# Four cores' areas of an image laid as a pinwheel: 129 by 127 pixels each, 137 pairs of blocks in place of 145

### What is the reference?

```python
# _gn: group norm, 32 groups, over the whole image
def reference(x, fft_filter, w_in, w_dw, w_out):   # P = 8
    t = einsum('bchw,oc->bohw', _gn(x), w_in)
    tp = t.reshape(b, hid, hb, P, wb, P)
    tf = rfft2(tp, axes=(3, 5))
    tf = tf * fft_filter[None, :, None, :, None, :]
    tp = irfft2(tf, s=(P, P), axes=(3, 5))
    t = tp.reshape(b, hid, h, w)
    t = conv_general_dilated(t, w_dw, (1, 1), 'SAME', feature_group_count=hid)
    x1, x2 = t[:, :hid // 2], t[:, hid // 2:]
    g = gelu(x1) * x2
    return x + einsum('bchw,oc->bohw', g, w_out)
```

### What was edited?

The four areas of an image are turned by 90 degrees each in place of being mirrored. Each is 129 rows by 127 columns (with one pixel more at its corner, in column 128 of the last row), so that the right rim falls on column 127, which the core's own blocks hold. The 17th pair of each strip is gone, with the "right" product and its evacuation: one such pair is left, for the rightmost block of the bottom row with the block above it. The groups hold 4 pairs each and the last 5: 8 x 16 + 9 = 137 pairs. The last window has 2 rows in place of 1, in its taps, its output products, its sum and its store. The arrays of x and of the output in DRAM have 129 rows a core. The windows stay 128 columns wide.

```diff
--- before.py
+++ after.py
@@ -50,8 +50,10 @@
 MOST = NPAIR + 1
 UNIT = 2
 XRING = 6
-STRIP_PAIRS = PARTS * NPAIR + 1
+STRIP_PAIRS = PARTS * NPAIR
 PAIRS = OWN * STRIP_PAIRS + 2 * NPAIR + 1
+LAST_ROWS = 2
+ROWS = SIDE + 1
 UNITS = -(-PAIRS // UNIT)
 AHEAD = 3
 BXRING = AHEAD + 2
@@ -80,7 +82,7 @@
 
 def has_more(g):
 
-    return g % PARTS == PARTS - 1 or g == GROUPS_X - 1
+    return g == GROUPS_X - 1
 
 
 def pairs_of(g):
@@ -91,9 +93,8 @@
 
 def part_of(n):
 
-    S, q = n // STRIP_PAIRS, n % STRIP_PAIRS
-    p = min(q // NPAIR, (1 if S == OWN else PARTS - 1))
-    return S * PARTS + p, q - p * NPAIR
+    g = min(n // NPAIR, GROUPS_X - 1)
+    return g, n - g * NPAIR
 
 
 
@@ -103,7 +104,7 @@
 FIRST_COLS = 3 * PC // 2
 WINDOWS = ([(0, 1, SR - 1, 0, FIRST_COLS), (0, 1, SR - 1, FIRST_COLS, SIDE - FIRST_COLS)]
            + [(S, 0, SR, 0, SIDE) for S in range(1, OWN - 1)]
-           + [(OWN - 1, 0, SR // 2, 0, SIDE), (OWN - 1, SR // 2, SR // 2, 0, SIDE), (OWN, 0, 1, 0, SIDE)])
+           + [(OWN - 1, 0, SR // 2, 0, SIDE), (OWN - 1, SR // 2, SR // 2, 0, SIDE), (OWN, 0, LAST_ROWS, 0, SIDE)])
 NW = len(WINDOWS)
 
 TENSOR_WINDOWS = (NW - 3, NW - 2, NW - 1)
@@ -169,7 +170,7 @@
 
 def half_rows(w, h):
 
-    mid = win_rows(w) // 2
+    mid = win_rows(w) // 2 if win_rows(w) > LAST_ROWS else 0
     return slice(0, mid) if h == 0 else slice(mid, win_rows(w))
 
 
@@ -378,7 +379,7 @@
 
         def t_whole(S):
 
-            return USE["right", S] + 1
+            return (USE["t", S, PARTS - 1, KT - 1] if S < OWN else USE["right", S]) + 1
 
         def dw_ops(w, k):
 
@@ -416,12 +417,12 @@
             return USE["t", 0, 1, KT - 1] + 1 if w == 0 else t_whole(win_strip(w))
 
 
-        y_last = xt[:, XRING - 1, UNIT - 1].rearrange("p (m c) -> p m c", m=KT)
+        y_last = xt[:, XRING - 1].rearrange("p q c -> p (q c)").rearrange("p (m r c) -> p m r c", m=KT, r=LAST_ROWS)
 
         def y_of(w, m):
 
             if w == NW - 1:
-                return y_last[:, m:m + 1]
+                return y_last[:, m]
             rows, cols = area(w)
             if w == NW - 2:
 
@@ -445,7 +446,7 @@
         def t_bank(S, p, k):
 
             cols = PC if S < OWN else 2 * PC
-            rows = SR if S < OWN else 1
+            rows = SR if S < OWN else LAST_ROWS
             return bank(USE["t", S, p, k])[:, 0:rows * cols].rearrange("p (r c) -> p r c", c=cols)
 
         block = ctx.enter_context(nc.Block())
@@ -544,8 +545,8 @@
 
             pool.wait_ge(stat_ready, KT)
 
-            nc.gpsimd.memset(t_buf[:, :, :, :, 0:1], 0.0).then_inc(zeroed, 1)
-            nc.gpsimd.memset(t_buf[:, 0, :, 1, 1:TW], 0.0).then_inc(zeroed, 1)
+            nc.gpsimd.memset(t_buf[:, :, :, :, 0:TW:TW - 1], 0.0).then_inc(zeroed, 1)
+            nc.gpsimd.memset(t_buf[:, 0, :, 1, 1:TW - 1], 0.0).then_inc(zeroed, 1)
             nc.gpsimd.memset(pool_s[:], 0.0).then_inc(pool_step, 1)
 
             def add_x(w, m):
@@ -683,8 +684,8 @@
                     o = t_bank(S, p, k)
                     if S == OWN:
 
-                        o = o[:, 0, q * 2 * EDGE:(q + 1) * 2 * EDGE].rearrange("p (a c) -> p a c", a=2)
-                        px = by_patch[:, :, 0]
+                        o = o[:, :, q * 2 * EDGE:(q + 1) * 2 * EDGE].rearrange("p r (a c) -> p r a c", a=2)
+                        px = by_patch[:, :, 0:LAST_ROWS].rearrange("f a r c -> f r a c")
                     else:
                         o = o[:, :, q * EDGE:(q + 1) * EDGE]
                         px = dftt_s[:]
@@ -695,11 +696,10 @@
             def inverse_right(S):
 
                 use = USE["right", S]
-                pairs = pairs_of(min((S + 1) * PARTS, GROUPS_X) - 1)
+                pairs = pairs_of(GROUPS_X - 1)
                 wait(pe, emptied, use - O_BANKS + 1)
 
-                px = (by_patch[:, 0, 0, 0:2] if S == OWN
-                      else dftt_s[:].rearrange("f (r c) -> f r c", c=EDGE)[:, :, 0])
+                px = dftt_s[:].rearrange("f (r c) -> f r c", c=EDGE)[:, EDGE - 2:EDGE + LAST_ROWS, 0]
                 for k in range(KT):
                     mm = nc.tensor.matmul(bank(use)[:, k * SR:k * SR + px.shape[1]],
                                           tf[:, pairs[NPAIR] % TFRING, k * P:(k + 1) * P], px,
@@ -804,8 +804,8 @@
 
             def evacuate_inverse(S, p, k):
 
-                done = KT * (S * PARTS + p) + S
-                rows, cols = (1, 2 * PC) if S == OWN else (SR, PC)
+                done = KT * (S * PARTS + p)
+                rows, cols = (LAST_ROWS, 2 * PC) if S == OWN else (SR, PC)
                 act.wait_ge(d_done, done + k + 1)
                 if p == 0:
                     buffer_free(S, k)
@@ -814,10 +814,10 @@
 
             def evacuate_right(S):
 
-                act.wait_ge(d_done, KT * min((S + 1) * PARTS, GROUPS_X) + S + 1)
-                rows = 1 if S == OWN else SR
+                act.wait_ge(d_done, KT * GROUPS_X + 1)
+                rows = 2 + LAST_ROWS
                 for k in range(KT):
-                    last = nc.scalar.activation(t_buf[:, S % 2, k, 2:2 + rows, TW - 1],
+                    last = nc.scalar.activation(t_buf[:, S % 2, k, 0:rows, TW - 1],
                                                 bank(USE["right", S])[:, k * SR:k * SR + rows],
                                                 ACT.Identity, bias=beta[:, k:k + 1])
                 last.then_inc(emptied, 1)
@@ -849,7 +849,7 @@
 
                 act.wait_ge(emptied, t_whole(S - 1))
                 buffer_free(S, k)
-                nc.scalar.activation(t_buf[:, S % 2, k, 0:2], t_buf[:, (S - 1) % 2, k, SR:SR + 2],
+                nc.scalar.activation(t_buf[:, S % 2, k, 0:2, 0:TW - 1], t_buf[:, (S - 1) % 2, k, SR:SR + 2, 0:TW - 1],
                                      ACT.Identity).then_inc(halo_ready, 1)
 
             def make_diag():
@@ -1113,7 +1113,7 @@
                 if n >= TFRING:
 
                     g = part_of(n - TFRING)[0]
-                    dve.wait_ge(d_done, (g + 1) * KT + g // PARTS + has_more(g))
+                    dve.wait_ge(d_done, (g + 1) * KT + has_more(g))
                 nc.vector.tensor_tensor(tf[:, n % TFRING], mix_bank(n), fil[:], ALU.mult).then_inc(tf_ready, 1)
                 low_part(n + AHEAD)
 
@@ -1276,7 +1276,7 @@
                             filtered(pairs[i])
 
 
-def _constants(np):
+def _constants(np, turns):
 
     rows = np.arange(EDGE)
     basis, entries = [], []
@@ -1297,7 +1297,7 @@
                 for f in (np.cos(angle), np.sin(angle)):
                     basis.append(f * np.sqrt(2.0) / EDGE)
                     entries.append(weight)
-    basis = np.stack(basis)
+    basis = np.rot90(np.stack(basis), turns, axes=(1, 2))
     n = len(basis)
     dft = np.zeros((2, EDGE, EDGE, 2, n))
     for patch in range(2):
@@ -1323,20 +1323,17 @@
     x = np.asarray(x)
     w_in, w_dw, w_out = np.asarray(L0_conv_w_in), np.asarray(L0_conv_w_dw), np.asarray(L0_conv_w_out)
     fft = np.asarray(L0_conv_fft_filter)
-    shared = {"w_in": w_in[order].T[inner], "w_out": w_out.T, **_constants(np)}
+    shared = {"w_in": w_in[order].T[inner], "w_out": w_out.T}
     shared = {k: np.ascontiguousarray(v) for k, v in shared.items()}
-    reverse = (-np.arange(EDGE)) % EDGE
     maps = []
     for b in range(NB):
 
         image = np.ascontiguousarray(x[b][inner].reshape(KT, P, NCHUNK, CHUNK).transpose(0, 2, 1, 3))
         for c in range(CORES // NB):
 
-            turn = slice(None, None, -1 if c // 2 else 1), slice(None, None, -1 if c % 2 else 1)
-            mine = x[b][(slice(None), *turn)]
-            taps = w_dw[order][:, 0][(slice(None), *turn)]
-
-            filt = fft[order][:, reverse] if c // 2 != c % 2 else fft[order]
+            mine = np.rot90(x[b], c, axes=(1, 2))
+            taps = np.rot90(w_dw[order][:, 0], c, axes=(1, 2))
+            filt = fft[order]
 
             n = SIDE // EDGE + 1
             patches = mine[inner, :n * EDGE, :n * EDGE].reshape(CH, n, EDGE, n, EDGE).transpose(1, 3, 2, 4, 0)
...
-    out = nc.dram_tensor("out", (KT, P, SIDE, SIDE), F32, kind="ExternalOutput").ap()
+    out = nc.dram_tensor("out", (KT, P, ROWS, SIDE), F32, kind="ExternalOutput").ap()
...
+            mine = np.rot90(image, c, axes=(1, 2))
+            part = r.results[b * (CORES // NB) + c]["out"].reshape(CH, ROWS, SIDE)
+            mine[:, :ROWS, :SIDE - 1] = part[:, :, :SIDE - 1]
+            mine[:, ROWS - 1, SIDE - 1] = part[:, ROWS - 1, SIDE - 1]
```

More of the change, by code:

```diff
@@ L1350 @@
                         pair = patches[2 * S:2 * S + 2, p * NPAIR + q]
+                    elif q == NPAIR:
+                        pair = patches[n - 2:n, n - 1]
                     else:
@@ L1358 @@
                 "x_px": px.reshape(UNITS, P, UNIT * CH),
-                "x_own": np.ascontiguousarray(mine[:, :SIDE, :SIDE].reshape(KT, P, SIDE, SIDE)),
+                "x_own": np.ascontiguousarray(mine[:, :ROWS, :SIDE].reshape(KT, P, ROWS, SIDE)),
```

(12 more changed lines are left out.)

### Where does the old version spend its time?

The page is one execution under the profiler, slowest core; times in us unless marked ns, Lnnn a source line. Parts: engine busy times, 40 slices in busy tenths (PEclk is TensorE's granted clock), DMA queues, the critical chain, the costliest instruction groups (busy, mean ns, idle before and its releaser), DMA issues.

```text
span 942.2 us, 10236 instructions; the slowest of 8 cores (939.0 to 942.2 us)
## 1 busy us (share of the span) xinstructions
PE 603.4 (64%) x3779; PEld 559.2 (59%) x3779; DVE 809.0 (86%) x873; ACT 403.9 (43%) x688; POOL 68.3 (7%) x83
## 2 busy tenths in 40 slices
PE   0000000000020199999999999999999999999996
PEld 0000000000010199898989999999999999999655
DVE  3877797779767837898899999999999999999894
ACT  0000000000010024454767877877778678677522
POOL 0000000000000000001023011020110120110101
PEclk9999999999999999999999999999999999999999
DMA  8999999999999512227399679699598887798817
GB/s 243 336 343 342 337 337 336 338 341 334 323 342 322 187 58 68 68 60 107 87 162 200 151 166 238 171 220 230 157 258 191 221 201 192 183 232 217 197 71 209
DMA packets 61493, 206.68 MB, mean 219 GB/s; under 512 B 27828, under 2 KB 29956, under 8 KB 41732
## 3 DMA queue, kind: packets, MB, share of 16 engines
q1 hardware_dynamic: 43348, 157.46, 50.5%
q0 software_dynamic: 18096, 48.57, 28.7%
HBM read 155.68 MB, written 25.17 MB: 192 GB/s over the span
## 4 chain that ended last, share of the span: by engine, by line
PE 51%; DMA 28%; DVE 15%; issue 4%; ACT 1%; SPq 1%; DVEq 0%; POOL 0%; ACTq 0%
DMA t_buf<-in_x_all 27%; PE ps L691 8%; PE ps L628 8%; PE ps L656 6%; PE ps L657 6%; PE ps L658 6%; DVE acc L1152 6%; DVE y L1064 5%; PE ps L746 3%; PE ps L723 2%; PE ps L724 2%; PE ps L725 2%; PE ps L726 2%; PE ps L727 2%; PE ps L641 2%
## 5 line engine op out<-in xcount | busy, mean ns | idle before, releaser
L1152 DVE SCALAR_TENSOR_TENSOR acc<-t_buf,taps,acc 128x2048 f32<-128x2048 f32 (+4 forms) x216 | 385.3, 1788 | 3.6
L1064 DVE BATCH_NORM_STATS2 y<-t_buf 128x6 f32<-128x512 f32 x384 | 236.6, 681 | 61.4 <-DMA t_buf<-in_x_all 61.1
L628 PE MATMUL ps<-dft_s,xt 128*128 128x128 f32 x870 | 124.2, 280 | 253.0 <-DMA xt<-in_x_px 253.0
L628 PEld LDWEIGHTS ps<-dft_s,xt 128*128 128x128 f32 x870 | 118.4, 195 | 259.2 <-DMA xt<-in_x_px 254.2
L784 ACT ACTIVATE bx_hi<-ps 128x384 fp32r<-128x384 f32 x145 | 71.9, 496 | 304.1 <-PE ps L628 300.4
L656 PE MATMUL ps<-wi_hi,bx_hi 128*128 128x384 f32 x435 | 159.4, 366 | 3.6 <-DVE tf L1117 2.3
L658 PE MATMUL ps<-wi_hi,bx_lo 128*128 128x384 f32 x435 | 147.1, 338 | 0.0
L657 PE MATMUL ps<-wi_lo,bx_hi 128*128 128x384 f32 x435 | 147.1, 338 | 0.0
L691 PE MATMUL ps<-dftt_s,tf 128*128 128x128 f32 (+1 forms) x816 | 106.6, 275 | 7.2 <-DVE tf L1117 7.2
L691 PEld LDWEIGHTS ps<-dftt_s,tf 128*128 128x128 f32 x816 | 103.0, 191 | 10.5 <-DVE tf L1117 10.4
L1117 DVE TENSOR_TENSOR tf<-ps,fil 128x384 f32<-128x384 f32 x145 | 79.9, 552 | 27.3 <-PE ps L658 25.6
(11 more groups left out here) (74 smaller groups left out, 600.5 us busy)
## 6 DMA issues: line engine op xcount, KB each, us to landing
t_buf<-in_x_all SPq DMA_DIRECT2D x94, 1024.0 KB, 16.4
xt<-in_x_px SPq DMA_DIRECT2D x72, 384.0 KB, 5.1
y<-in_x_own POOLq DMA_DIRECT2D x18, 1024.0 KB, 12.7
out<-y SPq DMA_DIRECT2D x18, 1024.0 KB, 8.5
tmp<-tmp POOLq DMA_DIRECT2D x12, 1024.0 KB, 9.1
acc<-tmp POOLq DMA_DIRECT2D x12, 1024.0 KB, 8.7
t_buf<-in_x_all SPq DMA_DIRECT2D x8, 256.0 KB, 14.7
y<-in_x_own POOLq DMA_DIRECT2D x3, 600.0 KB, 13.6
```

The lines of the kernel that those rows point to most:

```text
L628: mm = nc.tensor.matmul(dft_bank(n)[:, k * P:(k + 1) * P], xt[:, u % XRING, q, k * P:(k + 1) * P], dft_s[:], start=(k == 0), stop=(k == KT ...
L1064: ins = nc.vector.bn_stats(bnst[:, at:at + 6], ring[:, n % RING, i * BN:(i + 1) * BN])
L1152: nc.vector.scalar_tensor_tensor(dst, src, weight, dst, ALU.mult, ALU.add).then_inc(tap[k], 1)
```

### How fast was the old version?

| | before |
|---|---|
| time, median of 3 runs | 939.34 us (938.77 to 940.38) |
| profiled execution, the slowest core's span | 942.2 us |
| spans of the 8 cores | 939.0 to 942.2 us |
| PE busy | 603.4 us (64%) |
| DVE busy | 809.0 us (86%) |
| ACT busy | 403.9 us (43%) |
| DMA mean | 219 GB/s |

### Faster or slower?

The kernel now needs 1.0% less time.

Two executions of the kernel after took 929.85 and 929.20 us, against 938.77 to 940.38 us before: a ratio of 0.9896, 95% interval 0.988 to 0.9912, faster by 1.0%, or 9.8 us of 939.5 us.

The account below looks back on a forecast made before the run. The prediction took the full-strip steps to set the time, with TensorE and VectorE both nearly full: 939.3 - 14 (strips) + 2.7 (end) = 928 us, range 922 to 935 us.

Parts of the forecast that it names:

- The size of the gain in the strips: Eight full steps: each about 1.75 us shorter, 0.55 us of VectorE's work plus perhaps 1.2 us of its idle time; 14 us.
- The limit: Full strips: VectorE can follow TensorE down only by giving up idle time; if TensorE alone bound, the gain would be 21 us.
- TensorE's term: TensorE in each full step: removed pair 2.4 us, taken as 2.6 us with the right column's small products.
- The same gain for each of the eight steps: Steps over the full strips: about 1.75 us off a step, applied to all eight for 14 us.
- the strongest way to a slower kernel: Full strips: accumulating transfers and ScalarE's fixed task order hold steps at their old length, leaving 942 us; slower 0.04.
- The end: Last window, two rows: VectorE's taps 2.1 us more, TensorE's about 1.9 us beside; 2.7 us with last products and sums.
- VectorE's prices: VectorE: 0.55 us less for a removed pair; 0.13 us more for each of the last window's 16 tap operations.

### Why was the prediction right?

**The main cause.** The change makes the kernel faster by about 10 us because it takes one of 17 pairs of blocks out of each of the eight full strips, and with it 2.97 us of TensorE's busy time and 0.83 us of VectorE's out of each late step (one of the last four, in which one strip is worked off). Only 1.7 us of that shows in such a step (66.6 to 64.9 us), because VectorE was nearly as full as TensorE. TensorE set these steps before the change, VectorE does after it. Exactly one late step, in the slowest core of each kernel, in us:

| kernel | step | TensorE busy | idle | VectorE busy | idle |
|---|---|---|---|---|---|
| before | 66.58 | 66.58 | 0.00 | 64.59 | 1.99 |
| after | 64.88 | 63.61 | 1.27 | 63.76 | 1.12 |
| after, two small products more on VectorE | 65.27 | 63.62 | 1.65 | 64.15 | 1.12 |
| after, 1.05 us more on TensorE | 65.21 | 64.68 | 0.53 | 63.85 | 1.36 |
| after, 2.24 us more on TensorE | 66.47 | 65.94 | 0.53 | 64.03 | 2.44 |
| after, both the 2.24 us and the two products | 66.47 | 65.94 | 0.53 | 64.42 | 2.05 |
| after, one tap less on VectorE | 63.92 | 63.65 | 0.27 | 61.66 | 2.26 |

With more work on VectorE alone the step grows by just what VectorE's busy time grew, 0.39 us, and VectorE's idle time stays at 1.12 us: VectorE sets the step. With more work on TensorE, TensorE is down to 0.53 us of idle time and VectorE's grows: TensorE sets it, and then the two products on VectorE cost nothing. With a tap less on VectorE the step falls by 1.0 us only, to where TensorE's own work ends it. So TensorE alone would take 63.9 to 64.1 us (its 63.61 us with 0.27 to 0.53 us of idle time), and VectorE holds the step 0.7 to 1.0 us longer. What VectorE's 1.12 us of idle time consist of was not taken apart by a run; 0.8 us of them are two waits for TensorE's mixing, with or without the two products. With the 2.24 us put back the kernel was as slow as the old one (ratio 1.0006, 0.9995 to 1.0016), although its eight steps are still 3.7 us shorter in sum, 2.7 us of them in the second; its end is 1.7 us longer than before the change.

**The size of the gain in the strips** was forecast as eight steps of 1.75 us, 14 us, from 0.55 us less work for VectorE and 1.2 us of its idle time. It came to 13.8 us in the mean of the cores, and the late step of the table to 1.70 us. The split inside was a little different: VectorE's busy time fell by 0.83 us and its idle time by 0.87 us. The filter product of the pair is 0.55 us of the 0.83 us; where the rest comes from stays open. The limit was named rightly: by TensorE alone, eight times its 2.97 us would have given 24 us.

**TensorE's term was undersized**: the prediction took 2.6 us a step for the pair and the small products of the right column, and the busy time of a step fell by 2.97 us. The pair is 2.42 us, as read; the right column's six small products were put at 0.2 us and are 0.58 us in the chain of waits before:

```profile
584.03 0.58 PE ps L704 x6
```

It cost the sum nothing, since TensorE's saving was not what limited the late steps.

**The same gain for each of the eight steps** is where the prediction failed. That the sum came out is in part luck: the errors cancelled. The gains were 2.8, 3.2, 0.2, 1.7, 1.5, 1.7, 1.8 and 1.0 us. In the first step VectorE had room (41 of 54 us busy before): nearly all of TensorE's 3 us shows, and 2.24 us put back on TensorE cost 2.1 us. But the two small products on VectorE alone cost 0.39 us there too, and nothing beside TensorE's 2.24 us; why is open. The second step gave 3.2 us although TensorE does not set it after the change: 1.05 us put back there cost nothing, and 2.24 us only 0.5 us, while the two products on VectorE, 0.39 us of work, cost 0.4 us. With both engines' work put back it is still 2.7 us shorter than before the change. The trace has two things that make up the 3.2 us: VectorE's busy time in that step fell by 1.0 us and its idle time by 2.2 us. VectorE waits less for ScalarE (2.75 us ahead of a product that needs a GELU's result then, 1.37 us now, and 1.05 us for a copy then, 0.26 us now), and beside the filter product it makes one remainder fewer (L1130, 0.55 us). The lines of the timeline before and after, with the idle time and its releaser in brackets, first before:

```profile
402.49 0.56 DVE L1130 TENSOR_TENSOR bx_lo<-ps,bx_hi 128x384 fp32r<-128x384 f32 x1 [1.05 <-ACT bx_hi L784]
444.44 1.41 DVE L1167 TENSOR_TENSOR acc<-acc,t_buf 64x1200 f32<-64x1200 f32 x1 [2.75 <-ACT t_buf L923]
```

and after:

```profile
395.57 0.56 DVE L1130 TENSOR_TENSOR bx_lo<-ps,bx_hi 128x384 fp32r<-128x384 f32 x1 [0.26 <-ACT bx_hi L784]
434.31 1.41 DVE L1167 TENSOR_TENSOR acc<-acc,t_buf 64x1200 f32<-64x1200 f32 x1 [1.37 <-ACT t_buf L923]
```

That the new order of tasks shortened these waits was read and not tested.

The third step gave only 0.2 us. VectorE now waits there for ScalarE's product of the centre tap, 1.6 to 2.1 us in every core, where it had no such wait before; ScalarE makes that product only behind one for an accumulating transfer, and had itself waited 5.4 us for an earlier transfer to land (5.1 us before). In the slowest core, VectorE's wait with us in total, times and longest, and ScalarE's timeline:

```profile
DVE acc L1152 <- ACT acc L887: 1.7, 1, 1.7
...
479.66 2.19 ACT L906 ACTIVATE tmp<-t_buf,taps 128x1024 f32<-128x1024 f32 x2 [5.37 <-DMA acc<-tmp]
483.52 2.21 ACT L887 ACTIVATE acc<-t_buf,taps 128x1024 f32<-128x1024 f32 x2
```

So what the prediction named as the strongest way to a slower kernel, transfers and ScalarE's fixed order holding the steps at their old length, may exist in one step of eight. It is read and not shown: with one tap less on VectorE the wait is gone in every core and this step falls by 2.24 us, so VectorE's own work and order have a part in it.

**The end** was forecast to grow by 2.7 us and grew by 3.4 us in the mean of the cores (84.8 to 88.2 us). It is what follows the eight full steps. With one row in place of two in the last window, it is 85.6 us, 2.6 us less, and 0.9 to 1.9 us less than in five other kernels with both rows. Its parts came as read: the 16 tap operations on VectorE went from 351 to 484 ns, 2.1 us together, and TensorE's 90 tap products from 32.91 to 34.79 us, side by side. The other 0.8 us stay open. The granted clock goes with it, though no run separated that: in the kernels with two rows in the last window, the cores with 0.97 or 0.98 over the end needed 85.5 to 87.1 us for it, and those with 0.94 or 0.95 87.7 to 89.2 us. In the run of the kernel after no core had 0.97.

**VectorE's prices.** The filter product of 384 elements took 551 ns. The Trainium skill, "VectorE: DVE Perf Modes", section on the TRN2 errata, gives (N + 151) / 0.96 ns for a float32 sum of two tensors; taken for the filter product, that is an estimate of 557 ns, and the trace agrees. The 133 ns that a tap operation costs more for 128 elements more are 128 / 0.96 ns, which agrees with the clock of 0.96 GHz in the Specifications of that page.

### What carries over to other kernels?

Where two engines are both above 95% busy in a repeated step, the step lasts as long as the fuller one needs, with the idle time that this engine cannot give up (here up to 0.5 us on TensorE and 1.1 us on VectorE): take what a change removes from each, and the gain is what the second engine's work and idle time allow, here 1.7 of 3.0 us. The next saving has to come from the engine that took over. The same two products on VectorE cost nothing in a late step that TensorE set, and 0.39 us in one that VectorE set. Price an added instruction by the distance of starts (0.20 us) and not by its recorded length (0.29 us). Look at each step by itself: the first three and the end had other limits than the late ones, and a mean was right only because they cancelled.

### What did the runs show of the hardware?

A short wait of TensorE can cost twice. In the profiled run after the change, the fourth step is 66.4 to 66.6 us in four cores, 66.1 us in one and 64.9 us in three. In all eight cores TensorE waits 3.1 us just ahead of it for VectorE's filter product. In the slowest core the clock falls behind that wait, and the mixing products come at nearly twice their distance for about 2 us, and the six products of the forward transform ahead of them take 1.49 us in place of 0.83 us; the timeline of TensorE:

```profile
511.93 1.26 PE L692 MATMUL ps<-dftt_s,tf 128*128 128x128 f32 x8 [3.10 <-DVE tf L1117]
...
514.92 0.52 PE L659 MATMUL ps<-wi_hi,bx_lo 128*128 128x384 f32 x1
515.24 0.52 PE L657 MATMUL ps<-wi_hi,bx_hi 128*128 128x384 f32 x1
...
516.41 0.34 PE L658 MATMUL ps<-wi_lo,bx_hi 128*128 128x384 f32 x1
516.59 0.34 PE L659 MATMUL ps<-wi_hi,bx_lo 128*128 128x384 f32 x1
```

They start 0.32 us apart (384 columns at 1.2 GHz) and then 0.17 to 0.18 us apart (at 2.4 GHz). In core 0 the granted clock was 0.66 over 510 to 515 us, in core 1 it was 1.00, though in both TensorE was busy for the same 1.90 us of the 5 us ahead. First core 0, then core 1:

```profile
505.00:510.00 5.00, 1.90 (x12) 1.58 (x11) 4.97 (x4) 3.24 (x5) 0.00 (x0) 1.00 1.30 188
510.00:515.00 5.00, 5.00 (x27) 5.00 (x27) 3.79 (x4) 3.14 (x5) 0.00 (x0) 0.66 0.01 1
...
505.00:510.00 5.00, 1.90 (x12) 1.58 (x11) 4.97 (x5) 3.26 (x5) 0.00 (x0) 1.00 1.20 181
510.00:515.00 5.00, 5.00 (x40) 5.00 (x39) 5.00 (x5) 3.92 (x6) 0.00 (x0) 1.00 0.04 6
```

Before the change the wait at that place was 0.80 us in the slowest core, and the granted clock was 1.00 in that step. By the Trainium skill, "TensorE: Matmul & The Clock Gate", Part 1, an idle array goes back to 1.2 GHz and the moment at which the clock changes varies from run to run. Core 0 agrees with the first; that core 1 kept its clock behind the same wait fits the second, though both are of one run. Here the wait grew from 0.8 to 3.1 us with the change, and in the five cores of eight with the longer step 1.2 to 1.7 us of the gain went back.
